# Softmax sums of a second attention: exponentials added over key tiles by GpSimd and VectorE ahead of one matmul of ones per unit

**Profile.** The page is one execution under the profiler, slowest core; times in us unless marked ns, Lnnn a source line. Parts: engine busy times, 40 slices in busy tenths (PEclk is TensorE's granted clock), DMA queues, the critical chain, the costliest instruction groups (busy, mean ns, idle before and its releaser), DMA issues.

```text
span 771.0 us, 11200 instructions; the slowest of 8 cores (760.7 to 771.0 us)
## 1 busy us (share of the span) xinstructions
PE 725.4 (94%) x4394; PEld 418.7 (54%) x4394; DVE 466.0 (60%) x899; ACT 426.4 (55%) x687; POOL 152.6 (20%) x104
## 2 busy tenths in 40 slices
PE   3699999999999998899998899999999997998998
PEld 2243434343433334444543388888886554547997
DVE  4868779979979968766660663333334444546333
ACT  1478898898888861566767352222222223545552
POOL 1000000000005019930000044322220310005552
PEclk9799999999999999999999988888888898999999
DMA  3013000000000000000000273222221195009400
GB/s 100 0 42 125 1 2 1 1 1 2 2 1 1 2 1 0 2 1 1 2 1 1 61 293 112 91 85 83 82 82 41 48 245 117 1 30 339 165 1 28
DMA packets 12486, 42.30 MB, mean 55 GB/s; under 512 B 3233, under 2 KB 4273, under 8 KB 11922
## 3 DMA queue, kind: packets, MB, share of 16 engines
q1 hardware_dynamic: 11858, 41.03, 17.1%
q10 hardware_dynamic: 576, 0.56, 0.3%
HBM read 37.05 MB, written 3.67 MB: 53 GB/s over the span
## 4 chain that ended last, share of the span: by engine, by line
PE 85%; DVE 8%; DMA 3%; ACT 2%; issue 1%; SPq 0%; POOL 0%; DVEq 0%; ACTq 0%
PE ps L660 20%; PE ps L1403 18%; PE ps L1413 9%; PE ps L675 7%; PE ps L1112 4%; PE ps L1061 4%; PE ps L1080 4%; PE ps L653 3%; PE ps L1703 3%; PE ps L1759 2%; PE ps L201 2%; DMA qk_sent<-qk_halves 1%; PE ps L1744 1%; DVE pair_in L782 1%; PE ps L1059 1%; DMA stack<-max_t_b 1%
## 5 line engine op out<-in xcount | busy, mean ns | idle before, releaser
L782 DVE TENSOR_SCALAR pair_in<-key_words,row_words 128x512 f32<-128x512 f32 x448 | 184.9, 490 | 20.4 <-PE ps L660 19.6
L870 ACT ACTIVATE pair_mid<-ps,row_bias 128x512 f32<-128x512 f32 x224 | 147.9, 688 | 34.6 <-PE ps L660 29.9
L660 PE MATMUL ps<-pair_in,w_hi 128*64 128x512 f16 x896 | 147.3, 393 | 2.9 <-DVE pair_in L782 2.8
L1143 DVE TENSOR_REDUCE maxes<-ps 128x2 f32<-128x1024 f32 x64 | 75.5, 1222 | 41.1 <-PE ps L1061 40.7
L660 PEld LDWEIGHTS ps<-pair_in,w_hi 128*64 128x64 f16 x896 | 51.9, 109 | 77.2 <-issue 16.8
L660 PE MATMUL ps<-pair_in,w_lo 128*64 128x512 f16 x448 | 89.3, 391 | 0.0
L1186 ACT ACTIVATE ex<-ps 128x512 f32<-128x512 f32 x112 | 61.5, 595 | 31.9 <-PE ps L1080 30.9
L1501 POOL TENSOR_TENSOR ffn_up_lo<-ffn_raw,ffn_up_hi 128x1024 fp32r<-128x1024 f32 x18 | 44.0, 2448 | 134.1 <-ACT ffn_up_hi L1475 134.1
L1443 DVE TENSOR_TENSOR ffn_inner<-ffn_silu,ps 128x512 f32<-128x512 f32 (+1 forms) x32 | 17.7, 554 | 82.7 <-PE ps L1403 80.3
L675 PE MATMUL ps<-pair_mid,w_slide 128*32 128x512 f32 x512 | 61.6, 598 | 0.0
L1454 DVE TENSOR_TENSOR ffn_down_lo<-ffn_raw,ffn_down_hi 128x512 fp32r<-128x512 f32 x32 | 42.0, 1316 | 31.9 <-ACT ffn_down_hi L1480 31.8
(11 more groups left out here) (245 smaller groups left out, 1223.3 us busy)
## 6 DMA issues: line engine op xcount, KB each, us to landing
ffn_raw<-in_w_ffn SPq DMA_DIRECT2D x32, 768.0 KB, 5.2
qk_sent<-qk_halves SPq DMA_DIRECT2D x4, 768.0 KB, 7.1
wb_qk<-in_wb_qk SPq DMA_DIRECT2D x1, 2048.0 KB, 13.4
stack<-qk_sent SPq DMA_DIRECT2D x8, 256.0 KB, 9.1
stack<-qk_sent SPq DMA_DIRECT2D x4, 384.0 KB, 8.0
lam_in<-in_lambdas SPq DMA_DIRECT2D x1, 1024.0 KB, 6.7
wb_v<-in_wb_v SPq DMA_DIRECT2D x1, 1024.0 KB, 15.0
wb_proj<-in_wb_proj SPq DMA_DIRECT2D x1, 1024.0 KB, 17.1
```

The lines of the kernel that those rows point to most:

```text
L660: s = nc.tensor.matmul(ps[F2 * half:F2 * half + F2, bank + which, :], w_part[:, :], words.rearrange("p (s two) -> p s two", two=2)[:, :, o ...
L782: s = nc.vector.tensor_scalar(p.pair_in[:, (4 * n + i) % N_PAIR, :], p.key_words[:, :], p.row_words[:, row:row + 1], None, ALU.min)
L870: nc.scalar.activation(p.pair_mid[:, n % NG, which, :], ps[:, bank + which, :], ACT.Relu, bias=bias).then_inc(p.mid_made, 1)
L1143: nc.vector.tensor_reduce(maxes[:, 2 * pair:2 * pair + 2, n], ps[:, 2 * pair:2 * pair + 2, :], AX.X, ALU.max).then_inc(maxes_made, 1)
```

**Old kernel.**

| | us |
|---|---|
| timed runs: median (lowest to highest, of 3) | 786.53 (773.19 to 831.45) |
| the profiled execution's own time | 772.26 |
| its span, slowest of 8 cores (lowest to highest) | 771.0 (760.7 to 771.0) |
| busy: TensorE matmul | 725.4 (94%) |
| busy: VectorE | 466.0 (60%) |
| busy: ScalarE | 426.4 (55%) |
| busy: GpSimd | 152.6 (20%) |

**Task.**

```python
x = x + _L0_attn_b_ref(_layernorm(x, axis=-1), ...)

def _L0_attn_b_ref(x, W_attn, W_proj, lambda_q1, lambda_k1, lambda_q2, lambda_k2):
    ...                                   # H = 16 heads, hd = 16, C = E // 2
    qkv = x @ W_attn
    q1, k1, q2, k2 = ...                  # (B, T, H, hd) each
    v = qkv[..., 4 * C:6 * C].reshape(B, T, H, 2 * hd)
    attn1 = jnp.einsum('bthd,bshd->bhts', q1, k1) * scale
    attn2 = jnp.einsum('bthd,bshd->bhts', q2, k2) * scale
    score = jax.nn.softmax(attn1 - lam * attn2, axis=-1)
    out = jnp.einsum('bhts,bshd->bthd', score, v)
    out = (1.0 - LAMBDA_INIT) * out.reshape(B, T, E)
    return out @ W_proj
```

**Change tried.** Instead of multiplying every exponential tile by ones on TensorE, the exponentials of a unit are added over the key tiles first (`add_b`, 128 x 1024 each: four heads by 256 queries), by GpSimd for units 0 and 1 and by VectorE for units 2 and 3. TensorE then multiplies the added tile by ones once per unit (`sums_b`); in the last unit the fourth key tile isn't added but multiplied by ones directly and accumulated. The sums go to the bank of `place_b`, VectorE takes the reciprocal from PSUM there, and ScalarE copies only the outputs. Reciprocal and multiplication are one instruction each for 256 queries instead of two for 128. The steps `sums_b` and `leave_b` of a unit come one key tile later in the order. An exponential buffer is now overwritten only after its addition too.

```diff
--- before.py
+++ after.py
@@ -1609,15 +1609,19 @@
                 order.append(("place_b", 1))
             if n + 2 < UNITS:
                 order.append(("max_b", n + 2, t))
+            if t and (n, t) != (UNITS - 1, NT - 1):
+                order.append(("add_b", n, t))
             if t:
                 order.append(("weighted_b", n, t - 1))
             elif n:
-                order += [("weighted_b", n - 1, NT - 1), ("leave_b", n - 1)]
+                order.append(("weighted_b", n - 1, NT - 1))
+            if n and t == 1:
+                order += [("sums_b", n - 1), ("leave_b", n - 1)]
             if n == UNITS - 1 and t == 2:
                 order.append(("early_b", 0))
         if n + 2 < UNITS:
             order.append(("place_b", n + 2))
-    order += [("weighted_b", UNITS - 1, NT - 1), ("leave_b", UNITS - 1), ("early_b", 1)]
+    order += [("sums_b", UNITS - 1), ("weighted_b", UNITS - 1, NT - 1), ("leave_b", UNITS - 1), ("early_b", 1)]
     return order + [("project_b", t) for t in range(NO)]
 
 
@@ -1641,6 +1645,7 @@
         signal("b_" + n) for n in ("exp_in", "ex_made", "weighted_done", "out_made", "r_sums_made", "divided",
                                    "proj_done", "x_added"))
     x_half_made, x_own_made = signal("b_x_half_made"), signal("b_x_own_made")
+    added, sums_done = signal("b_added"), signal("b_sums_done")
     stack, ones, q_scale, q_scale_made = w.stack, w.ones, w.q_scale, w.q_scale_made
     k_part, q_part = slice(0, S), slice(S, WIDE)
     sent = [signal(f"b_sent_{n}") for n in range(UNITS)]
@@ -1655,7 +1660,8 @@
     v = z
     ex = sb(mem, "ex_b", [P, N_EX, 2, OWN])
     out_t = sb(mem, "out_t", [P, UNITS, OWN])
-    leaving = sb(mem, "leaving", [P, 2, OWN])
+    leaving = sb(mem, "leaving", [P, OWN])
+    ex_sums = sb(mem, "ex_sums", [P, 2, HU, OWN])
     r_sums = sb(mem, "r_sums", [P, OWN])
     maxes = sb(mem, "maxes_b", [P, 2, HU, NO])
     max_t = sb(mem, "max_t_b", [HU, 2, OWN], F32R)
@@ -1665,6 +1671,19 @@
     sides = [step for step in order if step[0] in ("values_b", "product_b")]
     side_bank = {step: SIDES[i % ND] for i, step in enumerate(sides)}
     nth = numbered(order)
+
+    def ex_of(n, t):
+
+        return ex[:, PAIRED * t:PAIRED * t + PAIRED, :, :].rearrange("p a h s -> p (a h) s")
+
+    def add(queue, engine, n, t):
+
+        queue.wait_ge(ex_made, EXPS * n + PAIRED * (t + 1))
+        total = ex_sums[:, n % 2, :, :]
+        if t == 1:
+            queue.wait_ge(sums_done, n - 1)
+        queue.wait_ge(added, nth["add_b", n, t] - 1)
+        engine.tensor_tensor(total, ex_of(n, 0) if t == 1 else total, ex_of(n, t), ALU.add).then_inc(added, 1)
 
     def evacuated(queue, step):
 
@@ -1729,6 +1748,8 @@
                 pe.wait_ge(max_t_made, n)
             else:
                 bank_left(PLACE_BANK)
+            if n == UNITS - 1:
+                pe.wait_ge(r_sums_made, 1)
             for t in range(NO):
                 s = nc.tensor.transpose(ps[0:HU, PLACE_BANK, t * P:t * P + P], maxes[:, n % 2, :, t], k.ident[:, :])
             s.then_inc(maxes_turned, 1)
@@ -1752,25 +1773,38 @@
                 bank_left(OUT_BANK)
             pe.wait_ge(out_made, n)
             pe.wait_ge(ex_made, EXPS * n + PAIRED * (t + 1))
-            for columns, weights in ((slice(0, OWN), v), (slice(OWN, 2 * OWN), None)):
+            for g in range(HU):
+                i, first = EXPS * n + PAIRED * t + g // 2, P * n + 32 * g
+                s = nc.tensor.matmul(ps[32 * g:32 * g + 32, OUT_BANK, 0:OWN], v[:, t, first:first + 32],
+                                     ex[:, i % N_EX, g % 2, :], start=t == 0, stop=t == NT - 1)
+            s.then_inc(weighted_done, 1)
+        elif kind == "sums_b":
+
+            n, = at
+            last = n == UNITS - 1
+            pe.wait_ge(added, 3 * (n + 1) - last)
+            pe.wait_ge(max_t_made, min(n + 3, UNITS))
+            pe.wait_ge(r_sums_made, n)
+            for g in range(HU):
+                s = nc.tensor.matmul(ps[32 * g:32 * g + 32, PLACE_BANK, 0:OWN], ones[:, :], ex_sums[:, n % 2, g, :],
+                                     start=True, stop=not last)
+            if last:
+                pe.wait_ge(ex_made, EXPS * UNITS)
                 for g in range(HU):
-                    i, first = EXPS * n + PAIRED * t + g // 2, P * n + 32 * g
-                    lhs = ones[:, :] if weights is None else v[:, t, first:first + 32]
-                    s = nc.tensor.matmul(ps[32 * g:32 * g + 32, OUT_BANK, columns], lhs, ex[:, i % N_EX, g % 2, :],
-                                         start=t == 0 and weights is not None, stop=t == NT - 1,
-                                         skip_group_check=True)
-            s.then_inc(weighted_done, 1)
+                    s = nc.tensor.matmul(ps[32 * g:32 * g + 32, PLACE_BANK, 0:OWN], ones[:, :], ex_of(n, NT - 1)[:, g, :],
+                                         start=False, stop=True)
+            s.then_inc(sums_done, 1)
         elif kind == "early_b":
 
             t, = at
             pe.wait_ge(w.proj_loaded, 16)
-            pe.wait_ge(divided, NO * (UNITS - 1))
+            pe.wait_ge(divided, UNITS - 1)
             pe.wait_ge(max_made, HU * UNITS)
             for c in range(UNITS - 1):
                 nc.tensor.matmul(ps[:, t, :], out_t[:, c, t * P:t * P + P], w.proj[:, c, :], start=c == 0, stop=False)
         elif kind == "project_b":
             t, = at
-            pe.wait_ge(divided, NO * (UNITS - 1) + t + 1)
+            pe.wait_ge(divided, UNITS)
             nc.tensor.matmul(ps[:, t, :], out_t[:, UNITS - 1, t * P:t * P + P], w.proj[:, UNITS - 1, :],
                              start=False, stop=True).then_inc(proj_done, 1)
 
@@ -1810,17 +1844,14 @@
                                     ALU.max).then_inc(max_made, 1)
         elif kind == "leave_b":
             n, = at
+            dve.wait_ge(sums_done, n + 1)
+            dve.wait_ge(divided, n)
+            nc.vector.reciprocal(r_sums[:, :], ps[:, PLACE_BANK, 0:OWN]).then_inc(r_sums_made, 1)
             dve.wait_ge(out_made, n + 1)
-            for t in range(NO):
-                part = slice(t * P, t * P + P)
-                if n:
-                    dve.wait_ge(divided, NO * (n - 1) + t + 1)
-                nc.vector.reciprocal(r_sums[:, part], leaving[:, 1, part]).then_inc(r_sums_made, 1)
-            for t in range(NO):
-                part = slice(t * P, t * P + P)
-                dve.wait_ge(r_sums_made, NO * n + t + 1)
-                nc.vector.tensor_tensor(out_t[:, n, part], leaving[:, 0, part], r_sums[:, part],
-                                        ALU.mult).then_inc(divided, 1)
+            dve.wait_ge(r_sums_made, n + 1)
+            nc.vector.tensor_tensor(out_t[:, n, :], leaving[:, :], r_sums[:, :], ALU.mult).then_inc(divided, 1)
+        elif kind == "add_b" and at[0] >= 2:
+            add(dve, nc.vector, *at)
         elif kind == "project_b":
             t, = at
             dve.wait_ge(x_own_made, 1)
@@ -1862,15 +1893,15 @@
             i = EXPS * n + PAIRED * t + pair
             if i >= N_EX:
                 act.wait_ge(weighted_done, (i - N_EX) // PAIRED + 1)
+                act.wait_ge(added, 3 * (n - 1) + max(t, 1))
             act.wait_ge(exp_in, i + 1)
             nc.scalar.activation(ex[:, i % N_EX, :, :].rearrange("p h s -> p (h s)"), ps[:, EXP_BANKS[i % 2], :], ACT.Exp,
                                  scale=SCALE).then_inc(ex_made, 1)
         elif kind == "leave_b":
             n, = at
             act.wait_ge(weighted_done, NT * (n + 1))
-            act.wait_ge(divided, NO * n)
-            nc.scalar.activation(leaving[:, :, :].rearrange("p h s -> p (h s)"), ps[:, OUT_BANK, :],
-                                 ACT.Copy).then_inc(out_made, 1)
+            act.wait_ge(divided, n)
+            nc.scalar.activation(leaving[:, :], ps[:, OUT_BANK, 0:OWN], ACT.Copy).then_inc(out_made, 1)
             if n == UNITS - 1:
                 load_function(k, ACT.Sqrt)
 
@@ -1879,6 +1910,8 @@
             i, = at
             pool.wait_ge(z_t_made, i + 1)
             nc.gpsimd.tensor_scalar(z_own[:, i, :], z_t[:, i, 0:OWN], k.own[:, 0:1], None, ALU.mult).then_inc(half_taken, 1)
+        elif kind == "add_b" and at[0] < 2:
+            add(pool, nc.gpsimd, *at)
         elif kind == "own_rows":
             nc.gpsimd.tensor_scalar(x_own[:, :, :], x[:, 0:NO, :], k.own[:, 0:1], None, ALU.mult).then_inc(x_half_made, 1)
```

**After the run.** Change in run time: +1.4%.

| | before | after |
|---|---|---|
| timed runs, median (lowest to highest, of 5), us | 773.19 (771.82 to 831.45) | 787.68 (782.27 to 855.58) |
| the profiled execution's own time, us | 772.26 | 782.3 |
| its span on the slowest core (lowest to highest), us | 771.0 (760.7 to 771.0) | 781.1 (752.5 to 781.1) |
| busy on the slowest core: TensorE / VectorE / ScalarE / GpSimd, us | 725.4 / 466.0 / 426.4 / 152.6 | 731.1 / 473.1 / 425.3 / 167.0 |

The kernel became slower: the ratio of after to before is 1.0145, with a 95% interval of 1.0096 to 1.0194. It is taken from undisturbed runs, while the medians in the table hold runs in which the cores of one die were slowed as a whole.

What follows compares the result with a forecast made beforehand. The prediction took the kernel as bound by TensorE, 94% busy: 8 us removed, 2.5 us returned, deductions of about 1, 0.5 and 2.5 us, leaving about 1.5 us off 772.26 us. It forecast 771 us, range 767 to 787.

Steps and rivals of the forecast that it cites:

- 0.5 us less on TensorE in each of 16 steps: Second attention's exponentials stage: ones matmuls are half of a 1.00 us weighted step; removing them frees 8 us in all.
- 2.5 us back: Same stage: new matmuls on the added tiles, once per unit and twice in the last, five blocks of 0.5 us.
- a few deductions: From 5.5 us: about 1 us in units 0 and 1, 0.5 us for ScalarE's floor, about 2.5 us for VectorE.
- 1.5 us won: Whole kernel: the gain left after all deductions, about 1.5 us or 0.2% of the time.
- The strongest way to the other side: Units 0 and 1: GpSimd's six additions at 3.5 us each, TensorE waiting some 6 us, about 777 us; no separate chance.
- VectorE takes most of the gain: Units 2 and 3: five additions beside reciprocals delay unit 2's sums and the first early projection; about 2.5 us, the largest deduction.
- 4 of 5.5 us were to be lost: Exponentials stage: of TensorE's remaining 5.5 us, the shadow of VectorE's maximum, ScalarE's floor and VectorE's additions leave about 1.5 us.

**Why the prediction was wrong.**

**The main cause.** The changed kernel is 1.45% slower because TensorE runs at 1.2 GHz through much of the exponentials stage of the second attention. On the slowest core that stage takes 53.0 us at a mean granted clock of 0.63, against 41.1 us at 0.93 before the change. When the clock was held, by filler matmuls in the DMA wait ahead of the stage and by moving unit 0's multiplication to GpSimd, the stage took 44.0 to 44.1 us, against 44.2 to 44.3 us of the kernel before with the same filler at the same clock, and both kernels stood at a ratio of 1.0025 to the kernel before. These two ran on another chip, where the kernel before takes 765.07 us and the slowest cores ran this stage at 0.81. With the multiplication moved and no filler, two cores of one execution took 41.0 us at a mean clock of 0.96 and 56.8 us at 0.56 for the same instructions. That the 782.3 us of the profiled execution lie inside the stated 767 to 787 us is luck: the upper end was put there for the spread of the timed runs, not for the clock.

**The step that failed.** The prediction took every duration from rows at full clock and carried it over: 0.5 us less on TensorE in each of 16 steps, 2.5 us back, a few deductions, 1.5 us won. The clock was no term of the sum. In the trace of before the clock fell to 0.50 in the DMA wait ahead of the stage and was back about 6 us after TensorE resumed, with the ones matmuls in place; that it would also be back without them was taken for granted. It was not: with the ones matmuls left out of the kernel before, and nothing put in their place, the stage took 35.4 us on a core that regained the clock and 48.1 us on one that did not, and the kernel was 0.5% slower with 228 matmul records in the stage instead of 356. By the Trainium skill, page "TensorE: Matmul & The Clock Gate", section "What's actually happening", the throttled state is the default and activity releases it; the trace agrees: in both kernels the clock fell to 0.50 in the wait, and of the two slowest cores the one with the fuller stage had it back after 6 us, the other after 36. Why one core regains it early and another doesn't, with the same instructions, stays open; the longer wait was not on the slower core (4.18 us ahead of the stage of 41.0 us, 2.66 us ahead of that of 56.8).

**A wait that was not foreseen.** The prediction gave VectorE's multiplication no price while GpSimd adds. On a core with a full clock it took 2.42 us instead of 0.43, because GpSimd's additions ran beside it; the maxima came late, TensorE idled 3.25 us, and its clock fell again. Moved to GpSimd, it leaves 0.75 us of that idle time, so about 2.5 us are the wait itself and the rest is the clock. Moving this multiplication alone won nothing (ratio 1.0155), since most cores had not regained the clock by then; the filler alone won about half (1.008), since then all cores fell at this place; with both the kernel stood where the kernel before stands with the same filler.

**The rival that was named.** The strongest way to the other side was to be GpSimd, at 3.5 us an addition. It took 2.41 us, close to the 2.45 us of the sum, so neither its price nor VectorE's 1.22 us an addition (1.1 to 1.2 were estimated) is the cause. What GpSimd's additions did do is hold up VectorE's multiplication.

**The size at a held clock.** Here 1.5 us were forecast. With the filler in both kernels and the multiplication moved in the changed one, their times can't be told apart (766.65 against 767.05 us, equal ratios), and these are set by cores at 0.81. On cores at full clock the changed kernel is not the faster one either: the spans of cores with a mean clock of 0.98 or more in these timed runs have a mean of 745.6 us (742.1 to 748.2, 10 spans) with the change and 743.6 us (740.5 to 748.7, 22 spans) without it. What the ones matmuls are worth by themselves is seen where they are only left out and the clock comes back, 35.4 us of stage against 40 to 41; the sums and waits that replace them take that back. On the core with the stage of 41.0 us the chain of waits runs twice over VectorE's reciprocal of 1.76 us, ahead of the maxima of unit 3 and ahead of the first early projection. So the prediction was right that VectorE takes most of the gain, and undersized it: 4 of 5.5 us were to be lost, and nothing was left.

**A test that came out against the explanation as first put.** With the ones matmuls back as dead work beside the new sums, the clock was regained (mean 0.91 to 0.96) and the time still 1.25% above that of before. On one core that stage took 48.5 us at 0.96. The clock is not the whole price of the new order of work: with the old load on top, its sums and waits cost about 8 us, the wait behind the multiplication among them. Without that load, and with the multiplication moved, the removed matmuls make room for them, at 0.81 wholly and at full clock to within about 2 us.

**What to carry to other kernels.**

Before work is taken from TensorE in a stage that begins behind a wait, look at the granted clock by stretches: where the clock falls in the wait, a thinner stage can win it back so much later that it loses more than the removed work was worth, and then TensorE is busy for nearly the whole time with far fewer records. A kernel that only leaves the work out tells this in one run. When work goes to GpSimd, look at which VectorE instructions with two SBUF inputs fall beside it, and at who waits behind them.

**What the runs showed of the hardware.**

Cores that run the same instructions in one execution can part on the clock: of eight cores, one had a stage of 41.0 us at a mean of 0.96 and another one of 56.8 us at 0.56. In the changed kernel the stage stayed at 0.50 for 36 us behind a DMA wait in which TensorE idled 5.0 us, with TensorE busy 86 to 100% of each stretch. A VectorE multiplication of 128x256 from two SBUF tiles took 2.42 us beside GpSimd's addition and 0.43 us without it, while reductions from PSUM beside the same additions kept their 1.2 us.
